# A 128x1024 VectorE sum made by four instructions of 128x256 in a graph layer's edge loop

### What is the reference?

```python
def _L2_gnn_ref(h, edge_index, e, w1, b1, w2, b2, wg, bg, wu, bu):
    src, dst = (edge_index[0], edge_index[1])
    msg_in = jnp.concatenate([h[src], h[dst], e], axis=-1)
    messages = jax.nn.silu(msg_in @ w1 + b1) @ w2 + b2
    gates = jax.nn.sigmoid(msg_in @ wg + bg)
    messages = messages * gates
    agg = jax.ops.segment_sum(messages, dst, num_segments=n)
    ...
```

### What does the change do?

The one instruction over 1024 columns becomes four over 256 columns each, one per row of the quad. The waits ahead of it are the same, and the last of the four raises the semaphore.

```diff
--- before.py
+++ after.py
@@ -1614,9 +1614,10 @@
                     if item(1):
                         dve.wait_ge(e_back[(k - 1) % 2], landed(64, 2, q, k, 1))
                         dve.wait_ge(quad_in[(k - 1) % AHEAD], QUAD_BEFORE[2][(k - 1) % AHEAD] + landed(64, AHEAD, q, k, 1))
-                        to = E2[:, (k - 1) % 2, :, :].rearrange("p j f -> p (j f)")
-                        v.tensor_tensor(to, to, G[:, (k - 1) % 4 * 4:(k - 1) % 4 * 4 + 4, :].rearrange("p j f -> p (j f)"),
-                                        ALU.add).then_inc(ph["eg_done"], 1)
+                        for j in range(4):
+                            to = E2[:, (k - 1) % 2, j, :]
+                            last = v.tensor_tensor(to, to, G[:, (k - 1) % 4 * 4 + j, :], ALU.add)
+                        last.then_inc(ph["eg_done"], 1)
                     if item(7):
                         add(2)
                     if item(0) and not (isinstance(q, int) and q == QUADS - 1):
```

### Where does the old version spend its time?

One profiled execution on the slowest core, in us unless ns is written; L12 is line 12 of the kernel. 1 busy time (PEld: TensorE's weight loads), 2 busy tenths in 40 slices (PEclk: granted clock), 3 DMA queues, 4 the chain that ended last, 5 costly groups with the idle time before them and its releaser, 6 DMA issues. The chain is left out here.

```text
span 6202.4 us, 109574 instructions
## 1 busy us (share of the span) xinstructions
PE 4455.6 (72%) x21313; PEld 3381.1 (55%) x21314; DVE 3459.1 (56%) x11120; ACT 1898.7 (31%) x5384; POOL 3754.3 (61%) x3284
## 2 busy tenths in 40 slices
PE   3888888888544666666777878878885776776777
PEld 2666666666423444444556666666664554554556
DVE  6656566656452233333566666656664666666666
ACT  3322222222112222222233333333333334333343
POOL 2888888888626666666246565666643555555551
PEclk8555555555566666777888888888887667777778
DMA  5656655655534555555345554545542222222221
GB/s 165 97 90 93 91 90 90 92 92 90 90 88 135 156 151 159 151 158 153 111 137 150 149 150 144 149 147 148 151 129 74 42 43 41 42 43 42 41 43 44
DMA packets 937554, 658.88 MB, mean 106 GB/s; under 512 B 402828, under 2 KB 878955, under 8 KB 934290
## 3 DMA queue, kind: packets, MB, share of 16 engines
q0 software_dynamic: 212176, 281.46, 22.6%
q1 hardware_dynamic: 722294, 372.22, 22.2%
q10 hardware_dynamic: 2812, 2.00, 0.2%
HBM read 462.32 MB, written 224.57 MB: 111 GB/s over the span
## 5 line engine op out<-in xcount | busy, mean ns | idle before, releaser
L727 POOL DMA_INDIRECT sums<-work,idx x832 | 1286.8, 1547 | 323.2 <-issue 183.4
L1497 DVE TENSOR_TENSOR x_and_big<-psum,x_and_big 128x129 f32 (+2 forms) x2496 | 828.8, 332 | 1165.2 <-remote 610.7
L759 POOL DMA_INDIRECT G<-table,src_it x832 | 896.3, 1077 | 643.9 <-DVE work L1618 343.1
L759 POOL DMA_INDIRECT G<-table,work x782 | 756.4, 967 | 607.8 <-DVE work L1663 366.9
L759 POOL DMA_INDIRECT x_and_big<-table,work x782 | 749.5, 958 | 442.1 <-issue 214.8
L896 PE MATMUL psum<-work 128*128 128x128 f32 x1664 | 624.2, 477 | 197.3 <-DVE work L1544 117.4
L990 PE MATMUL psum<-x_and_big,oh 128*128 x1664 | 595.1, 521 | 83.2 <-ACT x_and_big L1198 34.8
L1144 ACT ACTIVATE work<-psum,work 128x128 f32<-128x128 f32 x832 | 305.4, 367 | 1070.0 <-PE psum L888 680.2
L896 PEld LDWEIGHTS psum<-work 128*128 128x128 f32 x1664 | 410.0, 305 | 383.6 <-DVE work L1544 246.8
L888 PE MATMUL psum<-x_and_big,work 128*128 x1664 | 585.3, 454 | 0.0
L861 PE MATMUL psum<-We,work 64*128 64x256 f32 x1568 | 335.4, 564 | 309.6 <-ACT work L1123 256.0
(11 more groups left out here) (240 smaller groups left out, 7677.8 us busy)
## 6 DMA issues: line engine op xcount, KB each, us to landing
work<-e_pre SPq DMA_DIRECT2D x832, 128.0 KB
e_pre<-work SPq DMA_DIRECT2D x196, 512.0 KB
G<-e_meta SPq DMA_DIRECT2D x832, 64.0 KB
work<-e_a SPq DMA_DIRECT2D x195, 128.0 KB
e_a<-in_edge_attr_dram SPq DMA_DIRECT2D x51, 488.0 KB
sums<-work,idx POOLq DMA_INDIRECT x832
G<-table,src_it POOLq DMA_INDIRECT x832
sums<-x_and_big POOLq DMA_DIRECT2D x4, 3264.0 KB
```

The source lines that it names most:

```text
L727: pool.indirect_dma_start(sums[k % COPIES], bass.IndirectOffsetOnAxis(ap=idx[:, k:k + 1], axis=0), z_out[:, k, :], None, compute_op=ALU.ad ...
L759: pool.indirect_dma_start(to, None, tab, bass.IndirectOffsetOnAxis(ap=of[:, n:n + 1], axis=0)).then_inc(quad_in[n // 4 % AHEAD], 16)
L1497: v.tensor_tensor(to, ps, to, ALU.add).then_inc(EDGE[layer]["acc_done"], 1)
```

### What were the times without the change?

| what | us |
|---|---|
| median of three runs | 6205.23 |
| profiled execution | 6204.06 |
| its span | 6202.4 |
| TensorE matmul busy | 4455.6 (72%) |
| VectorE busy | 3459.1 (56%) |
| GpSimd busy | 3754.3 (61%) |
| ScalarE busy | 1898.7 (31%) |

### What was predicted before the run?

The prediction took layer 2's loop to alternate between back-to-back VectorE work and stalls starting elsewhere, seemingly in TensorE's instruction arrival. Of 41 us extra VectorE time about a third, +14 us, was counted, giving 6219 us, range 6203 to 6243.

### Faster or slower?

The edit cost 0.99% of the run time.

| | before | after |
|---|---|---|
| median, us | 6206.88 (6 runs, 6198.91 to 6214.35) | 6267.12 (6 runs, 6265.20 to 6272.51) |
| ratio | | 1.0099, 95% interval 1.0086 to 1.0112 |
| span of the profiled execution, us | 6202.4 | 6265.9 |

The kernel became slower by about 61 us, 53 to 69 us by the interval. That is outside the forecast range and above the 6246 us that would hold if VectorE's calculated additional time had been critical in every quad.

The account below looks back on a forecast made before the run.

Parts of the forecast that it names:

- the forecast range: Whole kernel after the change: 6203 to 6243 us, around a predicted 6219 us.
- the 6246 us: Layer 2 edge loop: kernel time if VectorE, and so its added time, were critical in every quad.
- 0.20 us more in a quad: Layer 2 sum: four pieces of 256 hold VectorE about 1.34 us, where one of 1024 held it 1.13.
- the 41 forecast: Layer 2 edge loop: 0.20 us more VectorE time in each of 208 quads, 41 us in all.
- a third, +14 us: Layer 2 edge loop: share of VectorE's extra 41 us expected to reach the end; the rest vanishes in idle time.
- priced at nothing beyond their time: VectorE's three extra instructions per quad: about 0.07 us a start, and fetching them priced at nothing.
- the later release of the gathers' buffers: GpSimd waits for the sum's end 90 times, 343.1 us; later release reaches gathers, but those waits are themselves slack.
- a fixed background that could only swallow delay: Layer 2 loop: stalls starting elsewhere alternate with back-to-back VectorE stretches; a stall later swallows part of their delay.
- the arrival of TensorE's instructions: Seeming origin of layer 2's stalls: TensorE's L925 matmuls wait 17.3 us for issue, 5.6 us for VectorE's L1598.

Follow-up runs that it names:

- two kernels of unchanged time: Against the kernel before, sum whole: three more instructions made from other operations, ratio 0.9999; three fulfilled waits added behind the sum, ratio 0.9998.
- a third, in the faster round: Kernel before plus one GpSimd memset of 128x1 in each layer 2 quad: 6154.07 us against 6155.98 in the same round, ratio 0.9998.

### Why was the prediction wrong?

The main cause of the measured 61 us is that the long instruction, which adds the gathered rows from SBUF to others in SBUF, was broken up; how this lengthens VectorE's idle time stays open. With four instructions trimmed to 205 columns each, so that VectorE had no more work than before (4.395 us in a pass against 4.389), the kernel still took 40 us more (ratio 1.0064, 1.0047 to 1.0081). The rest, about 22 us, is the difference between that kernel and the changed one (ratio 1.0099, 1.0086 to 1.0112), and fits VectorE's additional work: with the sum left whole and 50 us of other work added, the kernel took 24 us more.

- **The price of the four pieces was right.** It was put at 0.20 us more in a quad, from 1.13 us for 1024 columns and 0.60 us for 512. The trace after has 1.34 to 1.38 us for the four, start to next start, and 0.22 us more VectorE work in a pass, 46 us in the loop against the 41 forecast. The Trainium skill, "VectorE: DVE Perf Modes", section "The TRN2 errata — SBUF-src ops pay a fixed extra latency per instruction", gives (N+151)/0.96 ns for an fp32 addition of two tensors; worked out from it, an estimate, are 424 ns for 256 columns and 1224 for 1024. The trace agrees, with medians of 418 and 1216 ns from an instruction's start to its end.
- **The share of it that reaches the end was a little low.** The forecast took a third, +14 us, since VectorE idles in stalls anyway. With the sum left whole and one other instruction added, 50 us of VectorE work in the loop cost 24 us (ratio 1.0038, 1.0028 to 1.0047): about half. In its trace the idle time was 23 us shorter, 520 us where 543 had been. For additional work alone the forecast's +14 us was too small by about 10 us, and its range would have held the 24.
- **The failed step: the additional instructions were priced at nothing beyond their time, and the case of VectorE critical in every quad, 6246 us, served as the ceiling.** In place of nothing stand the 40 us of the trimmed pieces. What the split does besides is not a price per instruction: eight trimmed pieces that hold VectorE as long as the one instruction did cost 38 us, as four did with 40; three more instructions made from other operations, the sum whole, cost nothing (0.9999, 0.9986 to 1.0012); and three more waits that had long been fulfilled cost nothing (0.9998). Of what was changed in VectorE's program, only breaking up the sum cost anything beyond its working time.
- **What the forecast passed over on GpSimd.** It priced only the later release of the gathers' buffers. But a second tie stood in the trace before: a gather that started 0.15 us into the 1.22 us sum took 1.89 us, and its neighbours 0.95. Of the 832 gathers 79 took over 1.4 us, all while the sum ran; with four pieces 10 did. A shorter hold reads like a gain, and the changed kernel's GpSimd is indeed less busy (3718.4 us, before 3754.3). But it waits longer, 437.1 us for the sum instead of 343.1, and no time was won.
- **Is the missing hold the cause, or only a sign of it?** In all kernels the two go together: those with 70 to 80 long gathers cost nothing beyond their additional work, those with 4 to 23 cost 38 us or more. The strongest hint is a kernel whose VectorE program was not touched: with gathers of 8 rows instead of 128, it had 23 long gathers and took 40 us more, in a single run. Its gathers also followed each other faster, every 1.16 us instead of 1.25, so it would fit as well that an earlier GpSimd costs. That was to be tried by a memset of 0.11 us between gathers; but the memset went into a gap of 0.30 us, the gathers still came every 1.25 us, and the times stayed (ratio 1.0107, 1.0090 to 1.0125, with the split, 0.9998 without). So neither the pace of the gathers nor the moment at which single ones are held has been tried, and how either would lengthen the stalls stays open.
- **Where the 40 us show.** In idle time, not in work: with the four trimmed pieces VectorE's idle time in the loop was 589 us, with the eight 584 and with the gathers of 8 rows 588, where the kernel before had 543 and two kernels of unchanged time 547 and 552 (a third, in the faster round, 520). And in a rhythm: a pass with long stalls and one with short ones alternate, some 14.7 us for the two (14.9 with the changed kernel's longer sum). In the three kernels just named as slower and in the changed one, 49 to 58% of all pairs of successive passes take 14.3 to 15.1 us and 8 to 17% less than 13.5; in the kernel before and the three of unchanged time it is 25 to 33% and 29 to 34%. What was lost are above all the fast pairs. The forecast took the stalls for a fixed background that could only swallow delay, but their pattern depends on the schedule. It suspected the arrival of TensorE's instructions behind them. In one such stall TensorE's four transposes, with no wait between them in the program, did spread over 2.4 us instead of 0.63, but ScalarE and VectorE stood still at the same time, and three more waits in VectorE's program or 92% less gathered data did not shorten the stalls. Their origin stays open.

### What carries over to other kernels?

Where two engines run beside each other, look in the trace for instructions of one that get longer during a certain instruction of the other, before you split, merge or move that instruction: here 79 of 832 gathers were tied to the sum that way. Idle time is no reserve that only absorbs; an upper bound by "the additional work is critical every time" does not hold if the change can alter the stalls themselves. To take such a change apart, make the pieces smaller until the busy time is the old one, and put the same number of instructions elsewhere: two such kernels gave 40 us and 0 us, and with them the answer that no sum of durations had. And look in the trace whether a delay that was put in by hand delayed anything: here a memset of 0.11 us vanished in a gap of 0.30 us.

### What did the runs show of the hardware?

A gather of 128 rows issued by GpSimd takes 0.95 us, and the next starts 1.25 us after it; with 8 rows it is 0.85 and 1.16 us. Started during a VectorE addition of 128x1024 with both inputs in SBUF it takes up to 1.98 us: 78 of 101 such gathers took over 1.4 us, and these ended 0.81 to 0.82 us after that addition. With four pieces of 128x256 in a row 49 of 96 stayed at 1.0 us or less, 37 took up to 1.4 us, and 7 of the other 10 took 2.2 us. A memset of 128x1 (0.11 us) between two gathers did not move the second one. Cutting what the gathers' queue moved in the loop from 108.19 to 8.17 MB did not make the kernel faster (6255.66 us against 6215.21, a single run). VectorE additions of the same kind, back to back, cost about 0.07 us each beside 1.04 ns an element, down to 71 columns: eight pieces of 71 kept the pass's work at 4.400 us, where one instruction over 1024 had 4.389.
